# TensorE multiplies zeros in the waits of the second half's last stages, and the first half's sampled attention is placed at every fourth unit

## The chip, the cores and the metric

The program runs on the eight NeuronCores of one Trainium2 chip, four on each of two dies. Each core takes 4 of the 32 batch entries (4 x 64 = 256 tokens of 128 features) through the whole network; the cores do not talk to each other. Within a core five engines run their own instruction streams and meet only at semaphores: TensorE (PE, matmuls; its weight loads are PEld), VectorE (DVE), ScalarE (ACT), GpSimd (POOL) and SyncE (SP, which starts the DMAs). The metric is device time in microseconds of the slowest core.

## The reference

Four layers, each an attention-like part and a feed-forward part, all as `x = x + part(layernorm(x))`:

```python
x = x + topk_attention(layernorm(x), ctx)        # L0, 64 of 64 keys
x = x + lowrank_ffn(layernorm(x))                # L0
x = x + lstm_attention(layernorm(x), ctx)        # L1, a scan over the 64 steps
x = x + experts_top1(layernorm(x))               # L1, "mix4": 8 experts and a shared one
x = x + mlstm(layernorm(x), ctx, ctx)            # L2, "lstm5", ends in a norm per head ("heads5")
x = x + bit_ffn(layernorm(x))                    # L2, "ffn6": below
x = x + sampled_attention(ctx, layernorm(x))     # L3, "d7": below
x = x + experts_top2(layernorm(x))               # L3, "mix8"

def bit_ffn(x):      # both linear maps quantise their input per token to 8 bits
    h = bit_linear(x, w1)                        # 128 -> 512
    h = silu(depthwise_conv1d(h))                # 3 taps along the tokens
    return bit_linear(h, w2)                     # 512 -> 128

def sampled_attention(k, q):
    off = (q @ Wq.T + bq) @ Woff.T + boff        # 16 heads x 5 points for each query
    ix = position(off, query)                    # a fractional key index
    sk, sv = lerp(K, ix), lerp(V, ix)            # two neighbouring keys, weighted
    return softmax(Q . sk) @ sv @ Wo.T + bo
```

## The kernel before

Everything stays on the core. After layer 0 the 64 steps of the LSTM scan run one after another, and behind them the later stages work on tokens in two halves: the first half of the tokens (c = 0) goes through experts, lstm5 and ffn6 beside the scan's steps 33 to 64, the second half (c = 1, 31 of the 64 steps, 124 columns) after the scan, alone or beside the first half's sampled attention.

Each stage is a Python generator that issues its instructions and yields a unit number. After the scan two of them are merged by `side_by_side`, separately for each engine, but with the same keys: the second half's stages (`later_tensor(pe, 1)` and its twins for DVE and ACT; unit n stands at 3n) and the first half's sampled attention (`sampled_tensor(pe, 0)`, that is `d7_tensor`, and its twins; unit n stands at 5n + 15, the line of `sampled_slot`). Whichever has the lower key issues next, so this number alone sets how the attention lies among the second half's experts, norm 5, lstm5, heads5, norm 6 and ffn6. When both are through, the second half's own sampled attention follows alone, then norm 8 and mix8 on all 256 columns.

The sampled attention has 10 chunks (5 points for each of two groups of 8 heads). A chunk is: 4 matmuls that spread the key index (L1638), an absolute value on ACT (L1744), a clamp on DVE (L1707), and 16 small matmuls that sample keys and values (L1623; 32x32 each). After chunk 4 and chunk 9 DVE computes the scores (`scores`, L1684 to L1689, 4 instructions), ACT copies the values and takes the exponential (L1734, L1737), and DVE weighs and adds up the values (`weighted`, L1695 to L1700, 5 instructions). L1652 and L1654 turn and project the result.

A norm (`ln_tensor`, `ln_scalar`, `ln_vector`) is: L158 subtracts the mean on PE, L170 squares on ACT, L162 averages on PE, L172 is the square root on ACT, L175 and L180 are reciprocal and product on DVE. `alone=True` puts zero matmuls into it: `l_fill(n)` (L703) is n matmuls of 128x128 zeros by 384 columns in bf16, written to a part of PSUM bank 2 that nobody reads. The scan, norm 8 and mix8 have such fills before the change. The first half's samples are in banks 1 and 2, too.

ffn6 of the second half: L1440 turns x on PE, DVE quantises it (L1419 to L1429), L1445 turns it back, ACT copies it (L1502), L1452 multiplies by w1, ACT copies and applies the middle tap (L1506, L1509), DVE the outer taps (L1485, L1487), ACT and DVE the silu (L1512, L1490), L1458 turns, DVE quantises again, L1466 turns back, ACT copies (L1514), L1472 multiplies by w2, and DVE adds (L1495).

Of the kernel before, what the change touches and what calls it, by code (L numbers as in the profile page):

```python
# [31 lines left out]
FB = FF // 128  # L32
# [44 lines left out]
def build(nc, w, mask, out):  # L77
    ctx = ExitStack()
    with ctx:
# [9 lines left out]
        for pack, parts in PACKS.items():  # L89
            tiles[pack] = sb("pack_" + pack, [128, sum(c for _, _, c in parts)])  # L90
            loaded[pack] = sem("loaded_" + pack)
            at = 0
# [57 lines left out]
        def ln_index(c, which):  # L150
            if (c, which) == (0, 4):
                return 10
            if (c, which) == (1, 0):
                return 9
            return 5 + 5 * c + which
# [1278 lines left out]
        def b6_tensor(pe, u, c):  # L1434
            a0, a1 = RANGE_A[c]
            size = 2 * (a1 - a0)
            cols = PAIRS * size
            pe.wait_ge(ln_done, ln_index(c, 3) + 1)
            for i in range(PAIRS):
                mm = nc.tensor.transpose(ps[0:size, 4, cut(i, D)], b6_xn[:, cut(i, size)], ident)  # L1440
            mm.then_inc(b6_x_turned, 1)
            yield u["turn"]
            pe.wait_ge(b6_xq_ready, c + 1)
            for i in range(PAIRS):
                mm = nc.tensor.transpose(ps[:, 5, cut(i, size)], b6_xq[0:size, i, :], ident[0:size, 0:size])  # L1445
            mm.then_inc(b6_xq_turned, 1)
            for k in range(FB):
                yield u["up", k]
                if k == 0:
                    pe.wait_ge(b6_w_ready, 2)  # L1450
                    pe.wait_ge(b6_xqt_ready, c + 1)
                mm = nc.tensor.matmul(ps[:, 6 + k // 2, cut(k % 2, cols)], b6_w[0][:, cut(k, 128)], b6_xqt[:, 0:cols], start=True, stop=True)  # L1452
                mm.then_inc(b6_up, 1)
            for k in range(FB):
                yield u["h", k]
                if k == 0:
                    pe.wait_ge(b6_silu, c + 1)
                mm = nc.tensor.transpose(ps[:, 4, cut(k, NB)], b6_h[:, k, :], ident)  # L1458
            mm.then_inc(b6_h_turned, 1)
            for k in range(FB):  # L1460
                yield u["hq", k]
                if k == 0:
                    pe.wait_ge(b6_hq_ready, c + 1)
                    if c == 0:
                        pe.wait_ge(l_y_ready, T)
                mm = nc.tensor.transpose(ps[:, B6_TURN[c], cut(k, NB)], b6_hq[:, cut(k, 128)], ident)  # L1466
            mm.then_inc(b6_hq_turned, 1)
            for k in range(FB):
                yield u["out", k]
                if k == 0:  # L1470
                    pe.wait_ge(b6_hqt_ready, c + 1)
                mm = nc.tensor.matmul(ps[:, B6_OUT[c], 0:NB], b6_w[1][:, cut(k, 128)], b6_hqt[:, cut(k, NB)], start=k == 0, stop=k == FB - 1)  # L1472
            mm.then_inc(b6_out, 1)
# [120 lines left out]
        def d7_tensor(pe, h, c):  # L1594
# [5 lines left out]
            nc.tensor.matmul(ps[:, D7_SAMPLES, 0:D], d7_xn[:, :], v["q_w"], start=True, stop=True).then_inc(d7_qp, 1)  # L1600
            yield h + 1
            nc.tensor.matmul(ps[:, D7_MISC, D7_OFF:D7_OFF + PTS], d7_q[:, :], v["off_w"], start=True, stop=True).wait_op(d7_q_ready, c + 1, GE).then_inc(d7_off, 1)
            yield h + 3
            pe.wait_ge(d7_parts_ready, c + 1)
            for hh in range(2):
# [222 lines left out]
        def later_tensor(pe, c):  # L1828
# [4 lines left out]
            def norm(stage, which, src, cols, *weights):  # L1833
# [5 lines left out]
                if c == 0:  # L1839
                    yield from lnc_tensor(pe, u[stage], ln_index(c, which), src, cols, *weights, groups=NH if which == 2 else 1)  # L1840
                else:
                    yield from ln_tensor(pe, u[stage]["at"], ln_index(c, which), src, cols, *weights)

            yield from norm("norm4", 0, x_bt[:, :, a0:a1], na)
            if c == 0:
# [125 lines left out]

        def sampled_slot(unit):

            return 5 * (unit - SAMPLED) + 15

        def beside_slot(unit):
            return 3 * unit
# [253 lines left out]
```

## Time and profile before

| | |
|---|---|
| median of 3 runs | 535.15 us (534.6 to 536.46) |
| profiled execution | 536.32 us |
| its span, slowest core (4) | 534.8 us |
| spans of the 8 cores | 525.3 to 534.8 us |
| PE, DVE, ACT, POOL busy | 404.7, 278.0, 167.2, 50.5 us |
| mean granted TensorE clock, core 4 | 0.799 of full |

Times are microseconds from the core's first instruction. The span is what the profile covers; the profiled execution's own time is 1.5 us more. A granted clock of 1.00 is 2.4 GHz, 0.50 is 1.2 GHz; the chip grants one of the two, and each core has its own. "Idle before, releaser" in a row is the time in which an engine stood still ahead of it and whose work ended that.

In the profiled core the second half's experts begin at 374, its norm 5 at 405, lstm5 at 409.5, heads5 at 429, norm 6 at 434, ffn6 at 438, norm 7 at 458.6, the second half's sampled attention at 463, norm 8 at 486.5 and mix8 at 492.

### The profile page before, as it was taken

What the parts mean: (1) busy time and instruction counts of PE and PEld (TensorE: products, weight loads), DVE (VectorE), ACT (ScalarE), POOL (GpSimd) and SP (SyncE); (2) the same over time, 40 slices, a digit from 0 to 9 for tenths busy, and PEclk for the clock granted to TensorE, in tenths of its full rate; (3) what the DMA queues carried; (4) which work ended last, traced back from release to release, by engine and by line L of the source; (5) the groups of instructions that cost most, each with busy time, mean ns of one, the idle gap of its engine ahead of it and who ended that gap; (6) DMA issues with size and microseconds to landing.
All of it is one profiled execution on the core that took longest, in us unless ns stands there. A gap on an engine that the chain in (4) does not pass through costs nothing.

```text
span 534.8 us, 17336 instructions; the slowest of 8 cores (525.3 to 534.8 us)
## 1 busy us (share of the span) xinstructions
PE 404.7 (76%) x7374; PEld 266.6 (50%) x7374; DVE 278.0 (52%) x1049; ACT 167.2 (31%) x581; POOL 50.5 (9%) x144
## 2 busy tenths in 40 slices
PE   4568777797886887879988987886698853466697
PEld 2456434564353444456656544444587632353375
DVE  2323655334556654556765565665364476364554
ACT  2044343342221222233333233343225233353011
POOL 1530000015611000010003002000100000000000
PEclk9986866858887999988998678997587555576789
DMA  8100322222232000000000000000000000000000
GB/s 233 43 2 3 108 80 68 69 69 68 69 102 68 2 2 3 3 2 2 2 4 4 3 1 3 2 2 2 2 0 2 1 1 1 0 4 1 0 1 11
DMA packets 3820, 13.97 MB, mean 26 GB/s; under 512 B 544, under 2 KB 672, under 8 KB 3488
## 3 DMA queue, kind: packets, MB, share of 16 engines
q1 hardware_dynamic: 3744, 12.87, 8.5%
q8 instruction: 59, 0.97, 0.8%
q14 instruction: 17, 0.14, 0.1%
HBM read 12.73 MB, written 0.13 MB: 24 GB/s over the span
## 4 chain that ended last, share of the span: by engine, by line
PE 47%; DVE 27%; ACT 15%; issue 8%; DMA 2%; POOL 0%; POOLq 0%; SPq 0%; DVEq 0%; ACTq 0%
PE ps L703 5%; PE ps L709 5%; ACT l_p L772 4%; PE ps L741 3%; PE ps L721 3%; DVE l_uv L752 3%; PE ps L880 3%; DVE l_pt L761 2%; PE ps L889 2%; ACT l_tt L768 2%; PE ps L867 2%; DVE l_ct L754 2%; PE ps L292 2%; ACT l_tc L770 2%; DVE l_nmax L759 2%
## 5 line engine op out<-in xcount | busy, mean ns | idle before, releaser
L703 PE MATMUL ps<-l_fill 128*128 128x384 bf16 x248 | 61.8, 374 | 1.8 <-DVE m_l L1136 1.3
L752 DVE SCALAR_TENSOR_TENSOR l_uv<-l_tt 128x64 f32<-128x64 f32 x64 | 18.6, 291 | 44.9 <-ACT l_tt L768 44.5
L772 ACT ACTIVATE l_p<-ps,l_nmax 128x65 f32<-128x65 f32 x64 | 20.2, 316 | 59.8 <-DVE l_nmax L759 59.6
L721 PE MATMUL ps<-l_cq,l_hm 128*4 128x64 f32 x512 | 20.9, 237 | 21.3 <-DVE l_hm L757 21.2
L775 ACT ACTIVATE l_y<-ps,l_rcp 128x32 f32<-128x32 f32 x64 | 18.4, 287 | 47.2 <-PE ps L741 47.1
L703 PEld LDWEIGHTS ps<-l_fill 128*128 128x128 bf16 x248 | 21.1, 105 | 23.7 <-issue 14.5
L768 ACT ACTIVATE l_tt<-ps 128x96 f32<-128x96 f32 x64 | 16.0, 250 | 53.5 <-PE ps L709 52.6
L734 PE MATMUL ps<-l_sum,pack_lstm 128*4 128x1 f32 x512 | 13.9, 166 | 24.1 <-ACT l_p L772 23.8
L695 PE MATMUL ps<-pack_lstm,xn 128*4 128x128 f32 x512 | 30.0, 313 | 0.0
L726 PE MATMUL ps<-pack_lstm,l_hm 128*32 128x128 f32 x512 | 29.7, 308 | 0.0
L709 PE MATMUL ps<-pack_lstm,l_attn 128*4 128x128 f32 x504 | 28.6, 304 | 1.4 <-DVE l_attn L764 0.7
L731 PE MATMUL ps<-pack_lstm,l_hm 128*4 128x128 f32 x504 | 28.4, 300 | 0.0
L770 ACT ACTIVATE l_tc<-l_ct 128x4 f32<-128x4 f32 x64 | 13.1, 205 | 48.6 <-DVE l_ct L754 48.6
L760 DVE TENSOR_TENSOR l_ch<-l_cw,ps 128x256 f32<-128x256 f32 x64 | 26.9, 420 | 2.6 <-PE ps L726 2.6
L734 PEld LDWEIGHTS ps<-l_sum,pack_lstm 128*4 128x4 f32 x512 | 7.3, 85 | 41.4 <-ACT l_p L772 39.8
L764 DVE STREAM_TRANSPOSE l_attn<-l_y 128x32 f32<-128x32 f32 x64 | 13.5, 211 | 26.7 <-ACT l_y L775 26.4
L759 DVE TENSOR_REDUCE l_nmax<-ps 128x1 f32<-128x65 f32 x64 | 14.4, 224 | 22.3 <-PE ps L721 21.7
L741 PE MATMUL ps<-l_ch,l_pt 128*4 128x32 f32 x1024 | 20.6, 202 | 4.3
L175 DVE RECIPROCAL ln_r<-ln_r 128x124 f32<-128x124 f32 (+3 forms) x9 | 9.3, 1031 | 26.8 <-ACT ln_r L172 26.8
L721 PEld LDWEIGHTS ps<-l_cq,l_hm 128*4 128x4 f32 x512 | 7.3, 84 | 30.2 <-DVE l_hm L757 29.0
L232 POOL TENSOR_SCALAR lnc_y<-lnc_v 66x2 int32<-66x2 int32 (+3 forms) x7 | 1.3, 188 | 222.9 <-DVE lnc_v L221 222.9
L968 ACT ACTIVATE mx_th<-ps 128x248 f32<-128x248 f32 (+1 forms) x18 | 8.8, 486 | 42.1 <-PE ps L880 41.9
(374 smaller groups left out, 869.2 us busy)
## 6 DMA issues: line engine op xcount, KB each, us to landing
pack_moe<-in_moe SPq DMA_DIRECT2D x16, 433.0 KB, 3.4
pack_lstm<-in_lstm SPq DMA_DIRECT2D x1, 1634.5 KB, 15.4
pack_attn<-in_attn SPq DMA_DIRECT2D x1, 1048.5 KB, 8.4
pack_mid<-in_mid SPq DMA_DIRECT2D x2, 485.5 KB, 4.0
pack_mid<-in_mid SPq DMA_DIRECT2D x2, 485.0 KB, 3.7
pack_first<-in_first SPq DMA_DIRECT2D x1, 448.0 KB, 3.9
pack_ffn<-in_ffn SPq DMA_DIRECT2D x1, 402.5 KB, 9.8
out_x<-pack_first SPq DMA_DIRECT2D x1, 128.0 KB, 1.7
```

The source lines that it names most:

```text
L695: nc.tensor.matmul(g[32 * j:32 * j + B], xn[:, t:TOK:T], w_x[:, j, :], start=True, stop=False)
L703: nc.tensor.matmul(ps[:, SC, 128:128 + FILL], l_fill16[:, 0:128], l_fill16[:, 0:FILL], start=True, stop=True)
L709: mm = nc.tensor.matmul(g[32 * j:32 * j + B], l_attn[:, t - 1, 0:B], w_a[:, j, :], start=False, stop=True)
L721: mm = nc.tensor.matmul(score[32 * j:32 * j + B, 0:T], l_hm[:, cut(j, B)], l_cq[:, cut(j, T)], start=False, stop=True)
L726: mm = nc.tensor.matmul(hpart[t % 2][32 * b:32 * b + 32], l_h[:, b:b + 1].broadcast_to([128, 32]), v["wout_h"], start=True, stop=True)
L731: nc.tensor.matmul(g[32 * j:32 * j + B], l_h, w_h[:, j, :], start=False, stop=False)
L741: mm = nc.tensor.matmul(ctxt[t % 2][32 * j:32 * j + B], l_pt[:, 32 * k:32 * k + B], l_ch[:, k, cut(j, 32)], start=k == 0, stop=k == 1)
L752: nc.vector.scalar_tensor_tensor(l_uv[:, :, :], l_tt[:, 0:2, :], 1.0, l_tt[:, 2:5:2, :], ALU.add, ALU.mult).wait_op(l_tanh_ready, t + 1, G ...
L759: nc.vector.tensor_reduce(l_nmax[:, :], score, AX.X, ALU.max, negate=True).wait_op(l_scored, t + 1, GE).then_inc(l_max_ready, 1)
L760: nc.vector.tensor_tensor(l_ch[:, :, :], l_cw[:, :, :], spread(hpart[t % 2], 1, 2), ALU.add).wait_op(l_hp_ready, t + 1, GE).then_inc(l_ch_ ...
L768: nc.scalar.activation(l_tt[:, 0:3, :].rearrange("p a b -> p (a b)"), gates_of(t)[:, 0:96], ACT.Tanh, scale=0.5).wait_op(l_gates_ready, t ...
L772: nc.scalar.activation(l_p[:, :], score, ACT.Exp, bias=l_nmax[:, :], accum_out=l_sum[:, :]).wait_op(l_max_ready, t + 1, GE).then_inc(l_exp ...
```

## The change

`sampled_slot` becomes 4n + 15, so that the first half's sampled attention is issued in fewer of the second half's units and is done earlier. `ln_tensor` of the second half's norms 6 and 7 is called with `alone=True` (1 fill ahead of L162, 3 behind it, 5 behind the wait for the square root); norm 6 first waits until DVE and ACT have read the first half's samples from bank 2. In ffn6 of the second half 6 fills stand ahead of the wait for the quantised x, 4 behind the wait for ACT's copies, 4 behind the wait for the convolution, 7 ahead of the wait for the quantised h. The second half's sampled attention has 10 fills behind the projection to offsets. No other engine gets or loses an instruction. Lines from 1443 on have higher numbers in the new kernel (L1445 is L1447, L1452 L1454, L1458 L1465, L1466 L1475, L1472 L1481, L1623 L1634, L1638 L1649, L1652 L1663, L1654 L1665, L1684 L1695, L1695 L1706, L1700 L1711, L1707 L1718).

```diff
@@ b6_tensor (ffn6)
             yield u["turn"]
+            if c == 1:
+                l_fill(6)
             pe.wait_ge(b6_xq_ready, c + 1)
...
                 if k == 0:
+                    if c == 1:
+                        pe.wait_ge(b6_u_ready, FB * (c + 1))
+                        l_fill(4)
+                        pe.wait_ge(b6_conv, FB * (c + 1))
+                        l_fill(4)
                     pe.wait_ge(b6_silu, c + 1)
...
                 if k == 0:
+                    if c == 1:
+                        l_fill(7)
                     pe.wait_ge(b6_hq_ready, c + 1)
@@ d7_tensor (sampled attention), behind the matmul with off_w
+            if c == 1:
+                l_fill(10)
@@ later_tensor
-                    yield from ln_tensor(pe, u[stage]["at"], ln_index(c, which), src, cols, *weights)
+                    if which == 3:
+                        pe.wait_ge(d7_scored, 2)
+                        pe.wait_ge(d7_v_copied, 2)
+                    yield from ln_tensor(pe, u[stage]["at"], ln_index(c, which), src, cols, *weights, alone=which >= 3)
@@ sampled_slot
-            return 5 * (unit - SAMPLED) + 15
+            return 4 * (unit - SAMPLED) + 15
```

PE at the end of the second half's experts and in its norm 5 (L867 is the experts' down projection, L158 and L162 the norm, L1239 the first matmul of lstm5; the rest is the first half's attention). Before:

```order
L867 MATMUL ps<-mx_hid,pack_moe 128x124 x2
L1638 MATMUL ps<-d_ixt,d_sel 128x128 x4
L1623 MATMUL ps<-d_kvb,shared 32x32 x16
L867 MATMUL ps<-mx_hid,pack_moe 128x124 x2
L1638 MATMUL ps<-d_ixt,d_sel 128x128 x4
L1623 MATMUL ps<-d_kvb,shared 32x32 x16
L158 MATMUL ps<-pack_first 128x124
L162 MATMUL ps<-ln_q,pack_first 128x124
L1638 MATMUL ps<-d_ixt,d_sel 128x128 x4
L1623 MATMUL ps<-d_kvb,shared 32x32 x16
L1239 MATMUL ps<-pack_mid,l_xn 128x8 x2
```

The same place on PE after:

```order
L867 MATMUL ps<-mx_hid,pack_moe 128x124 x4
L1649 MATMUL ps<-d_ixt,d_sel 128x128 x4
L1634 MATMUL ps<-d_kvb,shared 32x32 x16
L158 MATMUL ps<-pack_first 128x124
L1649 MATMUL ps<-d_ixt,d_sel 128x128 x4
L1634 MATMUL ps<-d_kvb,shared 32x32 x16
L162 MATMUL ps<-ln_q,pack_first 128x124
L1634 MATMUL ps<-d_kvb,shared 32x32 x16
L1239 MATMUL ps<-pack_mid,l_xn 128x8 x2
```

Before norm 5 stood three chunks of the attention and now stand four, and a chunk that stood behind L162 is now ahead of it.

PE from heads5 over norm 6 to ffn6's first projection (L158 and L162 on l_h are heads5, the next pair norm 6). Before:

```order
L158 MATMUL ps<-l_h,pack_mid 128x124
L162 MATMUL ps<-ln_q,pack_mid 128x124
L1638 MATMUL ps<-d_ixt,d_sel 128x128 x4
L1623 MATMUL ps<-d_kvb,shared 32x32 x16
L158 MATMUL ps<-pack_first 128x124
L162 MATMUL ps<-ln_q,pack_first 128x124
L1638 MATMUL ps<-d_ixt,d_sel 128x128 x4
L1623 MATMUL ps<-d_kvb,shared 32x32 x16
L1440 MATMUL ps<-pack_first,b_xn 62x128 x2
L1623 MATMUL ps<-d_kvb,shared 32x32 x16
L1445 MATMUL ps<-pack_first,b_xq 128x62 x2
L1452 MATMUL ps<-b_xqt,pack_mid 128x124 x4
```

The same place on PE after:

```order
L158 MATMUL ps<-l_h,pack_mid 128x124
L162 MATMUL ps<-ln_q,pack_mid 128x124
L158 MATMUL ps<-pack_first 128x124
L1663 MATMUL ps<-pack_first,d_ctok 128x128
L703 MATMUL ps<-l_fill 128x384
L162 MATMUL ps<-ln_q,pack_first 128x124
L703 MATMUL ps<-l_fill 128x384 x8
L1665 MATMUL ps<-d_ctx,pack_mid 128x128
L1440 MATMUL ps<-pack_first,b_xn 62x128 x2
L703 MATMUL ps<-l_fill 128x384 x6
L1447 MATMUL ps<-pack_first,b_xq 128x62 x2
L1454 MATMUL ps<-b_xqt,pack_mid 128x124 x4
```

The chunks have gone to lstm5 and earlier; the turn of the attention's result (L1663) now stands between norm 6's two matmuls and its projection (L1665) ahead of L1440.

DVE from the end of lstm5 (L1341) over heads5 (L175, L180, L1369). Before:

```order
L1341 TENSOR_TENSOR l_h<-ps,l_n 128x124
L1707 TENSOR_SCALAR shared<-shared 128x512
L175 RECIPROCAL ln_r<-ln_r 128x124
L180 TENSOR_TENSOR hn<-ps,ln_r 128x124
L1369 SCALAR_TENSOR_TENSOR pack_first<-hn,pack_mid,pack_first 128x4x31
L1707 TENSOR_SCALAR shared<-shared 128x512
L1695 TENSOR_REDUCE d_sum<-d_sc 128x8
```

The same place on DVE after:

```order
L1341 TENSOR_TENSOR l_h<-ps,l_n 128x124
L1695 TENSOR_TENSOR shared<-ps,d_qt 128x320
L1698 TENSOR_REDUCE d_sc<-shared 128x40
L1699 TENSOR_REDUCE d_mx<-d_sc 128x8
L1700 TENSOR_TENSOR d_sc<-d_sc,d_mx 128x40
L175 RECIPROCAL ln_r<-ln_r 128x124
L180 TENSOR_TENSOR hn<-ps,ln_r 128x124
L1369 SCALAR_TENSOR_TENSOR pack_first<-hn,pack_mid,pack_first 128x4x31
L1706 TENSOR_REDUCE d_sum<-d_sc 128x8
```

The scores of the second head group stand ahead of heads5's reciprocal now (before they stood behind the quantising of x in ffn6), and what follows heads5 is the second group's weighing, before it was the first group's. On ACT the copy of values and the exponential of that group now stand ahead of heads5's square; before they stood ahead of the copy L1502 in ffn6.

## Rows read from the trace of the kernel before

**Rows 1.** The page: the head, and the granted clock in 40 slices of the span.

```profile
span 534.8 us, 17336 instructions; the slowest of 8 cores (525.3 to 534.8 us)
...
PEclk9986866858887999988998678997587555576789
```

**Rows 2.** Stretches of core 4: length, busy per engine, PEclk, DMA share, GB/s.

```profile
408.60:473.30 64.70, 37.62 (x461) 29.94 (x462) 32.43 (x92) 23.18 (x49) 0.00 (x0) 0.50 0.00 1
486.50:490.40 3.90, 3.70 (x9) 1.86 (x10) 0.42 (x1) 2.57 (x4) 0.00 (x0) 0.50 0.00 0
497.00:500.60 3.60, 1.08 (x6) 0.44 (x6) 2.58 (x13) 0.16 (x1) 0.00 (x0) 1.00 0.00 0
```

**Rows 3.** Timeline of PE, ffn6 and sampled attention: start, duration, instruction, count, idle before.

```profile
440.66 0.45 PE L1445 MATMUL ps<-pack_first,b_xq 62*128 62x62 f32 x2 [1.78 <-DVE b_xq L1429]
443.21 2.04 PE L1452 MATMUL ps<-b_xqt,pack_mid 128*128 128x124 f32 x8 [2.11 <-ACT b_xqt L1502]
...
450.37 1.09 PE L1458 MATMUL ps<-pack_first,b_h 128*128 128x128 f32 x4 [2.10 <-DVE b_h L1490]
...
468.54 0.44 PE L1606 MATMUL ps<-mx_ident,d_parts 128*120 128x128 bf16 x2 [3.43 <-DVE d_parts L1672]
469.53 1.87 PE L1638 MATMUL ps<-d_ixt,d_sel 120*128 120x128 bf16 x16 [0.55 <-ACT d_ixt L1731]
```

**Rows 4.** Timeline of PE: one form of matmul, and the fills, at either clock.

```profile
386.49 1.22 PE L880 MATMUL ps<-mx_xn,pack_moe 128*128 128x124 f32 x4
393.61 0.61 PE L880 MATMUL ps<-mx_xn,pack_moe 128*128 128x124 f32 x4
70.94 1.46 PE L703 MATMUL ps<-l_fill 128*128 128x384 bf16 x4
75.61 1.14 PE L703 MATMUL ps<-l_fill 128*128 128x384 bf16 x3
182.41 0.82 PE L703 MATMUL ps<-l_fill 128*128 128x384 bf16 x4
```

**Rows 5.** Timeline of PE, DVE and ACT, the first half's attention among other work.

```profile
403.50 0.39 PE L1638 MATMUL ps<-d_ixt,d_sel 120*128 120x128 bf16 x4
...
404.20 0.71 PE L867 MATMUL ps<-mx_hid,pack_moe 128*128 128x124 f32 x4
...
405.18 0.69 ACT L1744 ACTIVATE shared<-ps,pack_mid 128x512 f32<-128x512 f32 x1 [0.57 <-PE ps L1638]
...
426.71 0.61 PE L1638 MATMUL ps<-d_ixt,d_sel 120*128 120x128 bf16 x4
427.25 0.66 PE L1623 MATMUL ps<-d_kvb,shared 128*32 128x32 f32 x32
```

**Rows 6.** Timeline of PE, DVE and ACT, heads5 and norm 6.

```profile
428.94 0.29 DVE L1341 TENSOR_TENSOR l_h<-ps,l_n 128x124 f32<-128x124 f32 x1
430.18 0.27 ACT L170 ACTIVATE ln_q<-ps 128x124 f32<-128x124 f32 x1 [2.01 <-PE ps L158]
433.44 0.35 DVE L1369 SCALAR_TENSOR_TENSOR pack_first<-hn,pack_mid,pack_first 128x124 f32<-128x124 f32 x1
435.06 0.79 PE L162 MATMUL ps<-ln_q,pack_first 128*128 128x124 f32 x2 [0.36 <-ACT ln_q L170]
435.29 0.70 DVE L1700 TENSOR_REDUCE d_ctok<-shared 128x64 f32<-128x320 f32 x1
437.68 0.61 PE L1440 MATMUL ps<-pack_first,b_xn 128*62 128x128 f32 x2 [0.82 <-DVE b_xn L180]
```

**Rows 7.** Timeline of DVE and ACT in ffn6, the second head group's scores.

```profile
440.44 0.48 DVE L1684 TENSOR_TENSOR shared<-ps,d_qt 128x320 f32<-128x320 f32 x1
441.39 1.28 ACT L1737 ACT_TABLE_LOAD   x1
441.79 0.20 DVE L1689 TENSOR_TENSOR d_sc<-d_sc,d_mx 128x40 f32<-128x40 f32 x1
442.83 0.24 ACT L1502 COPY b_xqt<-ps 128x124 f32<-128x124 f32 x1
```

## The prediction

> **What bounds the kernel now.** I read the page first. Its clock row [rows 1] shows TensorE at about half speed in slices 31 to 35 of 40, and nowhere else for so long: that is the stretch of the change. The stretches say it exactly [rows 2]: from 408.6 to 473.3 the granted clock is 0.50, 1.2 GHz, and PE is busy for 37.62 of 64.70 us, DVE for 32.43, ACT for 23.18. No engine is full there. The time is a chain that hops from engine to engine, and PE's hops cost double. Two rows of one form give the price of the clock [rows 4]: L880 takes 1.22 us at the low and 0.61 us at the high clock, so half of a PE piece on the chain is to be had. How the clock moves is in the same view [rows 2]: it was still at 1.2 GHz from 486.5 to 490.4, where PE was busy 3.70 of 3.90 us with norm 8 and its fills, and stood at 2.4 GHz from then on; in 497.0 to 500.6 PE did only 1.08 us of work in 3.60, and behind it the clock fell. It is bought by nearly unbroken work and lost by a mostly idle stretch.
>
> Then the timeline of ffn6 [rows 3]: PE waits 1.78 us ahead of L1445, 2.11 ahead of L1452, 2.10 ahead of L1458. These waits are the room for the fills. A fill is 1.46 - 1.14 = 0.32 us at the low clock, and at the high clock about 0.82/4 = 0.2, at most [rows 4].
>
> **The change, part by part.** I walk it in order of time on core 4, as a delay against the old times.
>
> *The new place of the attention, up to lstm5's end.* A chunk costs PE 404.20 - 403.50 = 0.70 us at the high clock, and from 426.71 to 427.91 = 1.20 us at the low one, ACT 0.69 [rows 5]. Four chunks instead of three stand ahead of norm 5, where PE hardly waits: +0.7, and DVE's clamps among the experts' products some 0.3 more: +1.0. The next chunk moves between norm 5's matmuls, and ACT does two absolute values of 0.69 ahead of the square root that used to stand behind it; part of that fits into old waits: +0.8. The first group's scores now stand ahead of lstm5's gates on DVE. They take 441.99 - 440.44 = 1.55 us [rows 7], of which PE's first matmuls of lstm5 hide all but 0.4. Then lstm5, where PE is busy nearly all the time: one chunk more ahead of its picking matmuls, 1.20, and one more spreading (half a chunk) ahead, 0.57, less some 0.4 that PE used to wait: +1.3. The first group's weighing is in lstm5 now, too, but takes the place of an old wait for a clamp. Sum 1.0 + 0.8 + 0.4 + 1.3 = +3.5. Bounds: +1.5 if waits swallow more of it (only the added 1.20 and some 0.3 of DVE remain), +5 if nothing is swallowed.
>
> *heads5.* ACT's square followed lstm5's end (429.23) by 0.95 us [rows 6]. Now DVE runs the second group's scores from that end, 1.55 us, ACT their exponential, about 0.3, and only then the square: 1.85 - 0.95 = +0.9. The table load for the square root stays behind it.
>
> *norm 6.* L162 started at 435.06, 1.27 us behind the end of L1369 at 433.79 [rows 6]. Now L1663 stands ahead of it on PE and needs the second group's weighing, which DVE can only start at the end of L1369. The first group's weighing stood in the same place, with one clamp ahead of it, and ended at 435.99, 2.20 behind; without the clamp 2.0. Then L1663, about 0.35, and one fill, 0.32: L162 starts 2.7 behind, +1.4. Behind L162 eight fills and L1665 stand ahead of L1440. At the low clock the eight take 2.56 us, from about 0.6 behind L162's start, where L1440 used to start 2.62 behind L162 (437.68 - 435.06): the fills end at 3.2 and L1665 at 3.75, so +1.1. These are the places where a fill delays real work.
>
> *ffn6's entry.* Here something goes. The copy L1502 waited on ACT for the second group's exponential and a table load of 1.28 us and started at 442.83, though L1445 ended at 441.11 [rows 3, 7]. Both are done by then now, and the load for tanh falls into the convolution, on which DVE works with eight instructions. -1.7. So the first projection starts 3.5 + 0.9 + 1.4 + 1.1 - 1.7 = +5.2 late, with the clock as before.
>
> *The clock.* From L1663 to the end of the six fills behind L1440 PE has nearly unbroken work for 6.5 us, more than the 3.70 in 3.90 us that lifted the clock ahead of 490.4. I take it that it rises somewhere in there on every core: half of the remaining norm 6 fills, of L1440 and L1445, -0.7 on average, and L1452, 2.04 to about 1.0: -1.0. Behind L1452 there are eight fills in some 5 us. At the high clock these are 1.3 us of work, about as sparse as the 1.08 in 3.60 ahead of the fall. So I expect the clock to fall again before L1458, on most cores. At the low clock the same fills are twice as long, and L1458 (1.09), four fills ahead and seven behind make 4.6 us almost without a gap: on about half of the cores the clock comes back for the second turn and L1472 (2.04 like L1452), on the average -0.5, and -0.3 in norm 7. The ten fills take 3.2 us of the wait of 3.43 ahead of L1606 [rows 3] and lift the clock on a third of the cores ahead of L1638 (1.87), which otherwise gets it only by its own work: 2 us for a third, -0.7. Together -3.2. Too long a fill in norm 7 at the low clock costs 0.2 back. Bounds: 0, if zeros bring nothing here, and -6.5, if the clock stays at 1.00 from norm 6 to the last chunk (L1452, L1458, L1466, L1472 3.1; both norms 0.9; the rest of the attention 2.5).
>
> Here the Trainium skill can be weighed. TensorE: Matmul & The Clock Gate, section "HAM oscillation — how this bites in real kernels", says that a clock released by one burst is taken back when the wait behind it is long, so that each burst starts slow again. The fall behind 497.0 to 500.6 agrees. By the rule taken alone, the four-fill bursts would hold nothing, and the sum would be only the gain around norm 6 and L1452.
>
> *The sum.* +5.2 - 3.2 + 0.2 = +2.2 us for a typical core. The time is that of the slowest of eight, and each has its own phase of rises and falls: old spans ran from 525.3 to 534.8 [rows 1], so the slowest is one whose clock pays least; +0.4. From the profiled execution's 536.32 us that gives 538.9; it lay 1.2 us above the median of the runs, so 537.7 against 535.15, +0.5%.
>
> **The rivals.**
>
> *The clock stays up (faster).* One mechanism: fills and real work keep PE so busy from norm 6 to the attention that the clock never falls from about 445 to 476. It pays all of -6.5, and with it go most of the fills that delay real work in norm 6, another -0.9: 5.2 - 7.4 = -2.2, so 533 us. It decides at the convolution, where 1.3 us of fills meet 5 us: if that stretch reads 1.00, this one wins. For it speaks that the scan and mix8 hold the clock with fills; against it the fall at 500.6. 0.27.
>
> *The attention's new place costs little (no change).* If waits absorb it, lstm5 ends +1.5 instead of +3.5, and the rest is as forecast: +0.2 to +0.6, 535.5 us. For it: PE waits 27 of 64.7 us in the stretch. Against it: lstm5, where the chunks go, has few of these waits, while heads5 and norm 6, where they come from, hid them for nothing. 0.18.
>
> *The fills do not lift the clock.* The change then does not do what it says: the clock reads 0.50 to about 473 as before, and all of +5.2 with 0.2 to 0.6 of overlong fills remains: 541 us. Against it is the rise at 490.4 with fills of the same zeros. 0.10.
>
> **How the numbers follow.** Forecast 0.45, the rivals 0.27, 0.18 and 0.10. About 0.3% (1.6 us) is what a measurement of this kernel can tell from no change: 533.5 to 536.8 is the same. The forecast's own range is 536 to 540, and a seventh of it falls into no change. Faster: the first rival, 0.26 of its 0.27 and a little of the second, 0.27. Same: 0.18 of the second and some of the forecast, 0.2. Slower: 0.53. The range from 532 to 541 takes in the first rival's 533 and ends at the third's time.
>
> **What would show it.** In the profile after: L162 of norm 6 starts 2.7 us behind L1369's end (1.27 before), with PE idle until DVE's L1711; ACT's square in heads5 stands 1.85 us behind lstm5's end; L1454 starts 0.4 us or less behind ACT's copy, and the table load is gone from ahead of it; L1454 takes 1.0 us; the clock is back at 0.50 between it and L1465; lstm5's end, 429.23 before, comes about 3.5 us later. The forecast is wrong if the clock reads 1.00 throughout the convolution, or if lstm5 ends less than 2 us later.

## The result and the profile after

The changed kernel takes 539.25 us (median of 6 runs, 538.28 to 540.98); the kernel before, run beside it, 534.92 us (6 runs, 534.17 to 536.46). The ratio is 1.0078 with a 95% interval of 1.0056 to 1.01, so it is slower by 0.8%. The forecast was 537.7 us, with a range of 532 to 541 and the highest chance on slower.

The page of the kernel after: head, PE's busy time, the granted clock in 40 slices, and the group of the fills (busy us, mean ns of one, idle time ahead).

```profile
span 539.4 us, 17440 instructions; the slowest of 8 cores (528.0 to 539.4 us)
...
PE 417.6 (77%) x7423; PEld 271.8 (50%) x7423; DVE 278.1 (52%) x1049; ACT 167.9 (31%) x581; POOL 50.9 (9%) x144
...
PEclk9977665858697999988997685996588557986789
...
L703 PE MATMUL ps<-l_fill 128*128 128x384 bf16 x297 | 75.4, 383 | 5.0 <-DVE b_h L1496 1.8
```

Against [rows 1], slices 34 to 36 (about 445 to 485 us), which read 5, 5 and 7, now read 7, 9 and 8: TensorE ran at the high clock in a larger part of them, and e4 below shows that the zeros do it. And still the kernel is slower. The stage times say where the time went. The table is worked out from DVE's and PE's timelines: starts on each core, counted from the same core's start of the second half's experts (L180 to `mx_xn`), as a mean over the eight cores. Counted so, the scan, which ends at another time on each core and each run, drops out. One execution of each kernel was traced, so the table compares one with one.

| us from the experts' start | before | after | difference | forecast |
|---|---|---|---|---|
| norm 5's result (L180 to `l_xn`) | 34.1 | 35.4 | +1.3 | +1.8 |
| lstm5's end (L1341) | 54.1 | 57.9 | +3.8 | +3.5 |
| heads5's last (L1369) | 58.3 | 62.8 | +4.5 | +4.4 |
| norm 6's result (L180 to `b_xn`) | 62.1 | 67.7 | +5.6 | +5.8, less the clock |
| turn of x (L1440) | 62.5 | 69.1 | +6.6 | +6.9, less the clock |
| first projection (L1452, now L1454) | 68.0 | 72.8 | +4.8 | +5.2, less the clock |
| turn of h (L1458, now L1465) | 75.2 | 79.3 | +4.1 | |
| norm 7's result | 87.2 | 90.2 | +3.0 | |
| parts turned (L1606, now L1617) | 93.4 | 95.7 | +2.3 | |
| norm 8's result | 117.0 | 119.4 | +2.4 | +2.2 |
| the end (last L958) | 156.2 | 159.7 | +3.5 | +2.2 |

The path up to the first projection, timelines of core 4 in the kernel after: PE first, then DVE from lstm5's end to norm 6, then ACT in heads5.

```profile
438.40 0.76 PE L158 MATMUL ps<-pack_first 128*128 128x124 f32 x2 [2.86 <-DVE pack_first L1369]
440.04 0.45 PE L1663 MATMUL ps<-pack_first,d_ctok 128*128 128x128 f32 x1 [0.88 <-DVE d_ctok L1711]
440.27 0.53 PE L703 MATMUL ps<-l_fill 128*128 128x384 bf16 x1
440.59 0.63 PE L162 MATMUL ps<-ln_q,pack_first 128*128 128x124 f32 x2
441.01 2.77 PE L703 MATMUL ps<-l_fill 128*128 128x384 bf16 x8
443.57 0.64 PE L1665 MATMUL ps<-d_ctx,pack_mid 128*128 128x128 f32 x2
444.00 0.63 PE L1440 MATMUL ps<-pack_first,b_xn 128*62 128x128 f32 x2
444.43 1.19 PE L703 MATMUL ps<-l_fill 128*128 128x384 bf16 x6
447.01 0.30 PE L1447 MATMUL ps<-pack_first,b_xq 62*128 62x62 f32 x2 [1.39 <-DVE b_xq L1429]
447.75 1.86 PE L1454 MATMUL ps<-b_xqt,pack_mid 128*128 128x124 f32 x8 [0.44 <-ACT b_xqt L1511]
...
432.50 0.29 DVE L1341 TENSOR_TENSOR l_h<-ps,l_n 128x124 f32<-128x124 f32 x1
432.70 0.48 DVE L1695 TENSOR_TENSOR shared<-ps,d_qt 128x320 f32<-128x320 f32 x1
437.69 0.35 DVE L1369 SCALAR_TENSOR_TENSOR pack_first<-hn,pack_mid,pack_first 128x124 f32<-128x124 f32 x1
439.20 0.69 DVE L1711 TENSOR_REDUCE d_ctok<-shared 128x64 f32<-128x320 f32 x1
442.62 0.28 DVE L180 TENSOR_TENSOR b_xn<-ps,ln_r 128x124 f32<-128x124 f32 x1
...
434.44 0.26 ACT L170 ACTIVATE ln_q<-ps 128x124 f32<-128x124 f32 x1
434.71 1.28 ACT L172 ACT_TABLE_LOAD   x1
```

The new wait is in the second PE row: PE idles 0.88 us for L1711, the second group's weighing, and L162 starts 2.55 us behind the end of L1369 (440.59 - 438.04; 1.27 before, [rows 6]). `b_xn` is ready at 442.90, but L1440, queued behind eight fills and L1665, starts at 444.00. The wait of L1452 for the second group's exponential [rows 3, 7] has become 0.44 us.

The clock from there to the attention's chunks, as stretches of the same core (length, busy us with counts for PE, PEld, DVE, ACT and POOL, then PEclk, DMA share and GB/s):

```profile
444.50:447.90 3.40, 1.57 (x10) 0.85 (x9) 2.24 (x8) 0.26 (x1) 0.00 (x0) 1.00 0.00 0
447.90:451.40 3.50, 2.89 (x12) 1.86 (x12) 0.86 (x3) 2.18 (x8) 0.00 (x0) 0.51 0.00 0
451.40:454.80 3.40, 1.06 (x6) 0.42 (x6) 2.38 (x7) 2.15 (x3) 0.00 (x0) 1.00 0.00 0
454.80:458.20 3.40, 3.23 (x11) 1.63 (x11) 2.20 (x6) 0.00 (x0) 0.00 (x0) 0.50 0.00 0
458.20:471.80 13.60, 7.95 (x53) 5.08 (x54) 4.89 (x17) 4.86 (x9) 0.00 (x0) 1.00 0.00 1
471.80:478.70 6.90, 6.55 (x198) 5.01 (x199) 3.38 (x9) 5.05 (x8) 0.00 (x0) 0.51 0.01 2
```

It swings between 2.4 and 1.2 GHz, and with bad luck for the real work. In the third stretch, with the clock up, PE has mostly fills to do, 1.06 us in 3.40, and behind it the clock falls. The fourth holds L1465 and the seven fills behind it at the low clock, 3.23 us of work in 3.40, and behind it the clock comes back. So the clock is up in the end of the convolution, in which PE has no real work, and down for the matmul behind it. Five cores kept the high clock through L1454 (1.12 to 1.13 us), as core 0 here, whose L1465 is at the low one; three, core 4 among them, had lost it by then (1.86 to 1.95 us).

```profile
443.94 1.12 PE L1454 MATMUL ps<-b_xqt,pack_mid 128*128 128x124 f32 x8 [0.44 <-ACT b_xqt L1511]
450.19 1.09 PE L1465 MATMUL ps<-pack_first,b_h 128*128 128x128 f32 x4
```

What the prediction left as it was is mix8. There before and after run the same instructions, yet its time from norm 8's result to the end went from 39.2 to 40.3 us on the mean. The clock in it, before on core 0, before on core 4, and after on core 1:

```profile
494.30:501.10 6.80, 4.34 (x23) 2.79 (x22) 5.16 (x29) 0.80 (x2) 0.00 (x0) 1.00 0.01 2
501.10:507.90 6.80, 3.96 (x11) 2.24 (x12) 2.75 (x8) 0.00 (x0) 0.00 (x0) 0.50 0.00 0
507.90:532.20 24.30, 23.77 (x103) 17.81 (x101) 13.92 (x23) 4.78 (x8) 0.00 (x0) 1.00 0.00 1
```

```profile
491.70:500.60 8.90, 4.47 (x24) 2.91 (x24) 6.60 (x35) 0.80 (x2) 0.00 (x0) 1.00 0.01 2
500.60:510.80 10.20, 9.12 (x21) 5.47 (x21) 3.06 (x6) 0.60 (x2) 0.00 (x0) 0.50 0.00 0
510.80:532.20 21.40, 20.89 (x90) 15.83 (x89) 12.04 (x20) 4.17 (x7) 0.00 (x0) 1.00 0.01 1
```

```profile
496.70:505.10 8.40, 4.47 (x24) 2.91 (x24) 6.13 (x34) 0.80 (x2) 0.00 (x0) 0.99 0.00 0
505.10:515.30 10.20, 8.74 (x20) 5.37 (x20) 3.44 (x7) 0.60 (x1) 0.00 (x0) 0.50 0.00 0
515.30:537.00 21.70, 21.05 (x91) 15.93 (x90) 12.20 (x21) 4.18 (x7) 0.00 (x0) 1.00 0.00 1
```

At its start, where DVE and ACT pick the experts, PE has 4.3 to 4.5 us of work in 7 to 9, and the clock falls. Either it is low for 6.80 us, in which PE works for 3.96, and mix8 takes 37.9 us; or for 10.20, in which PE works for 8.7 to 9.1, and it takes 40.3 to 40.5. Before, cores 0 to 3 had the short one and cores 4 to 7 the long one; after, seven of the eight had the long one (core 4 took 39.7).

### The profile page after: what moved, and what is told of

The parts are those of the page before. It is cut to its first block, busy times and chain, and to the rows that moved or that the text cites. A ratio compares the mean times of both kernels' runs of the same rounds, so it can differ in the third digit from the quotient of the medians.

```text
span 539.4 us, 17440 instructions; the slowest of 8 cores (528.0 to 539.4 us)
## 1 busy us (share of the span) xinstructions
PE 417.6 (77%) x7423; PEld 271.8 (50%) x7423; DVE 278.1 (52%) x1049; ACT 167.9 (31%) x581; POOL 50.9 (9%) x144
## 4 chain that ended last, share of the span: by engine, by line
PE 49%; DVE 26%; ACT 15%; issue 7%; DMA 2%; POOL 0%; POOLq 0%; SPq 0%; DVEq 0%; ACTq 0%
PE ps L703 6%; PE ps L709 5%; ACT l_p L772 3%; PE ps L741 3%; PE ps L721 3%; PE ps L880 3%; DVE l_uv L752 3%; PE ps L889 3%; PE ps L867 2%; DVE l_pt L761 2%; ACT l_tt L768 2%; DVE l_ct L754 2%; DVE l_tt L753 2%; ACT l_tc L770 2%; DVE l_nmax L759 2%
## 5 line engine op out<-in xcount | busy, mean ns | idle before, releaser
L703 PE MATMUL ps<-l_fill 128*128 128x384 bf16 x297 | 75.4, 383 | 5.0 <-DVE b_h L1496 1.8
L703 PEld LDWEIGHTS ps<-l_fill 128*128 128x128 bf16 x297 | 26.8, 108 | 31.7 <-issue 21.3
L726 PE MATMUL ps<-pack_lstm,l_hm 128*32 128x128 f32 x512 | 31.1, 321 | 0.0
L731 PE MATMUL ps<-pack_lstm,l_hm 128*4 128x128 f32 x504 | 30.2, 316 | 0.0
L175 DVE RECIPROCAL ln_r<-ln_r 128x124 f32<-128x124 f32 (+3 forms) x9 | 9.3, 1030 | 27.5 <-ACT ln_r L172 27.5
L968 ACT ACTIVATE mx_th<-ps 128x248 f32<-128x248 f32 (+1 forms) x18 | 8.8, 487 | 40.8 <-PE ps L880 40.6
```

The source lines that it names most:

```text
L703: nc.tensor.matmul(ps[:, SC, 128:128 + FILL], l_fill16[:, 0:128], l_fill16[:, 0:FILL], start=True, stop=True)
L726: mm = nc.tensor.matmul(hpart[t % 2][32 * b:32 * b + 32], l_h[:, b:b + 1].broadcast_to([128, 32]), v["wout_h"], start=True, stop=True)
L731: nc.tensor.matmul(g[32 * j:32 * j + B], l_h, w_h[:, j, :], start=False, stop=False)
```

## Experiments

All ratios are to the kernel before, timed beside the experiment, with the 95% interval. That kernel took 534.68 us beside e1 to e4, 536.29 beside e5 to e8 and 535.31 beside e9 to e12, so between these groups the ratios compare, and not the times. Stage times are means over cores as in the table. The first four runs ask how much is the place and how much the fills: by my theory the place costs what the sum says and the fills earn part of it back; by the rival the place is nearly free and the fills do the harm. The others ask what mix8 gives back, and what a better version looks like.

**e1_slot4**: the new place alone, in the kernel before.

```diff
-            return 5 * (unit - SAMPLED) + 15
+            return 4 * (unit - SAMPLED) + 15
```

> The kernel before with sampled_slot at 4n + 15 alone, without a single new fill or wait. Theory A (the attention's new place costs some 5 us up to ffn6's entry, and the fills give back a part through the clock): no clock is gained, so this is slower than the changed kernel, 539.5 to 541 us against 535 of before; lstm5 ends 3.5 to 4.5 us later and the clock stays at 0.50 from norm 5 to the sampled attention. Rival B (the place is free, and the fills that stand in the way of real work cost the 4 us): within 0.3% of before, 534 to 536.

538.18 us, ratio 1.0074 (1.0048 to 1.01). The place alone is as slow as the whole change, though 1.3 us below the 539.5 to 541 that I had expected, and the rival's 534 to 536 is out. Its delays: +3.6 at lstm5's end, +5.1 at norm 6's result and at L1440, +3.5 at the first projection, +3.7 at norm 8's result, +2.7 at the end: mix8 was 1.0 shorter than before, its clock low for 6.9 us or less on every core. (Cores 4 and 7 fell for 6.8 us too, but later in mix8, which took 39.2 on them.) Core 0 from lstm5 to norm 7 is at 1.2 GHz throughout:

```profile
416.00:470.00 54.00, 25.57 (x268) 19.92 (x257) 26.32 (x74) 17.57 (x39) 0.00 (x0) 0.50 0.00 1
```

**e2_fills_slot5**: all new fills, the old place. The first half's samples are still being read in norm 6 there, so the fills of norm 6 and the six behind L1440 write to bank 7, and the wait for the samples stands ahead of those in the convolution.

```diff
-            return 4 * (unit - SAMPLED) + 15
+            return 5 * (unit - SAMPLED) + 15
-                l_fill(6)
+                l_fill(6, 7)
...
+                        pe.wait_ge(d7_scored, 2)
+                        pe.wait_ge(d7_v_copied, 2)
                         pe.wait_ge(b6_u_ready, FB * (c + 1))
```

> The changed kernel's fills with the attention in its old place, 5n + 15. The fills of norm 6 and the six ahead of the quantised x go to a free part of PSUM bank 7, since bank 2 still holds samples there; the wait for the samples to be read stands ahead of the four fills in ffn6. Theory A: the fills' gain without the place's price, 531 to 533.5 us, ffn6's first projection at the high clock. Rival B (fills cost): 537 to 540. Rival C (fills neither cost nor gain, the clock falls back too soon): 534 to 536.

535.53 us, 1.0022 (0.9999 to 1.0044): no gain, where I had expected 531 to 533.5. By stages: +1.4 at L1440 (fills in front of real work), -0.8 at norm 8's result, so 2.2 us were gained by the clock, and +0.4 at the end, because mix8 took 40.4 to 40.6 us on every core. By the stages the fills won 0.8 us up to mix8 and mix8 lost 1.2.

**e3_no_norm6_fills**: the change without norm 6's nine fills.

```diff
-                    yield from ln_tensor(pe, ..., alone=which >= 3)
+                    yield from ln_tensor(pe, ..., alone=which >= 4)
```

> The changed kernel without the nine fills of norm 6 (norm 7's stay). Theory A: the nine fills cost 0.7 to 1.4 us of delay ahead of L1440 and bring the clock up for L1454, about 1.3 us; without them the time moves by less than 1 us either way, 538.5 to 540, and L1454 takes 2.0 us again. Rival B (fills that stand in the way are the loss): 537 or less.

539.94 us, 1.0101 (1.0071 to 1.013), against 1.0078 for the whole change, with intervals that overlap. L1454 takes 2.04 us on all eight cores, as expected. L1440 came 1.3 us earlier than in the change, the first projection 1.1, but norm 7's result only 0.7 and norm 8's 0.5: these fills cost about 1.3 us in front of L1440 and earn back 0.8 later. They are nearly a wash.

**e4_thin_fills**: all fills of the change, 8 columns wide instead of 384.

```diff
-                nc.tensor.matmul(ps[:, SC, 128:128 + FILL], l_fill16[:, 0:128], l_fill16[:, 0:FILL], ...)
+                nc.tensor.matmul(ps[:, SC, 128:128 + width], l_fill16[:, 0:128], l_fill16[:, 0:width], ...)
```

> The changed kernel with its 41 new fills 8 columns wide instead of 384: the same instructions and waits, hardly any work in them. Theory A: it is the work that lifts the clock, so this is as slot 4 alone, 539.5 to 541 us, 0.50 up to the sampled attention; the fills' delay ahead of L1440 is gone (some 1 us less) against e1 no difference. Rival D (the clock has nothing to do with the fills' work, the extra waits alone set the time): as the changed kernel, 539.2, with the same clock rises.

540.49 us, 1.0118 (1.008 to 1.0155). Its stages are e1's within 0.3 us, L1440 at 67.9 (67.6 in e1), norm 8's result at 120.9 (120.7). The clock on core 3 from norm 6 to the parts of the attention, and norm 6's last eight fills and L1454 there:

```profile
437.00:471.00 34.00, 15.22 (x96) 12.28 (x96) 15.22 (x45) 9.86 (x21) 0.00 (x0) 0.50 0.00 1
```

```profile
439.56 0.27 PE L703 MATMUL ps<-l_fill 128*128 128x8 bf16 x3
440.31 0.27 PE L703 MATMUL ps<-l_fill 128*128 128x8 bf16 x5 [0.49 <-ACT ln_r L172]
...
445.46 2.04 PE L1454 MATMUL ps<-b_xqt,pack_mid 128*128 128x124 f32 x8 [0.44 <-ACT b_xqt L1511]
...
456.47 1.09 PE L1475 MATMUL ps<-pack_first,b_hq 128*128 128x128 f32 x4 [2.59 <-DVE b_hq L1429]
```

As many instructions, 0.54 us of work in place of 2.77, and no lift. It is their work that moves the clock; and L1440's delay is 5.3 us here against 6.6 with the wide fills, so it is their work that delays.

**e5_before_hold8**: the kernel before, with more fills in mix8 where it picks the experts. Its answer is about mix8 alone.

```diff
-                    l_fill(6)
+                    l_fill(14)
                     pe.wait_ge(m_shifted, 1)
-                    l_fill(4)
+                    l_fill(11)
...
+                    if second and c == 1:
+                        l_fill(11)
                     down(0)
```

> The kernel before with more fills in mix8's routing: 14 and 11 where 6 and 4 stood, and 11 more ahead of the first down projection. Theory A (mix8 takes 37.9 us on some cores and 40.5 on others of one run by where the clock falls in the routing, and nothing else): the clock stays at 1.00 from norm 8 to the end, mix8 takes 35 to 36.5 us on all cores and the spread between cores goes; the slowest core gains 4 us, 529.5 to 532. Rival E (mix8's length comes from something else, such as bank or DVE contention with the fills): no gain, 535 to 537.

533.06 us, 0.9931 (0.991 to 0.9952), a gain of 3.2 us in the medians; I had expected 4 us and 529.5 to 532. Mix8 took 36.2 us on seven cores and 37.5 on one. On core 3:

```profile
493.30:502.00 8.70, 7.81 (x46) 4.89 (x46) 6.43 (x34) 0.80 (x2) 0.00 (x0) 1.00 0.01 2
502.00:512.00 10.00, 9.94 (x45) 6.76 (x44) 5.75 (x11) 1.79 (x3) 0.00 (x0) 1.00 0.00 1
```

7.81 us of work in 8.70, where it was 4.47 in 8.90, and the fall is gone. The stages ahead of mix8 are 0.2 to 0.7 us later than in the kernel before, mix8 is 2.8 us shorter (36.4 against 39.2), so the gain that the stages show, 2.2 us at the end, is all there.

**e6_after_hold8**: the changed kernel with these fills in mix8.

```diff
@@ mix8, in the changed kernel
-                    l_fill(6)
+                    l_fill(14)
...
+                        l_fill(11)
```

> The changed kernel with the same more fills in mix8. Theory A (a part of what the change's fills gained is given back in mix8, because the earlier rise of the clock puts its fall into the longer of two patterns): mix8 takes the same as in the kernel before with these fills, so the difference between the two is only what the stages ahead show, +2.4 us: 532 to 534.5. Rival E: 539 or more.

536.87 us, 1.0012 (0.9988 to 1.0036); I had expected 532 to 534.5. Cores 0 to 3 had mix8 in 36.2 to 37.5 us, as foreseen, cores 4 to 7 in 39.4 to 41.0. The clock of core 6 in mix8:

```profile
500.00:505.00 5.00, 4.96 (x26) 2.78 (x25) 3.17 (x13) 0.00 (x0) 0.00 (x0) 0.81 0.00 0
505.00:515.00 10.00, 10.00 (x37) 6.76 (x37) 5.06 (x9) 1.79 (x3) 0.00 (x0) 0.81 0.01 2
```

A clock of 0.81 stands on all four cores of that die and on none of the other. On cores 0 to 3, which kept 1.00, the time from the experts' start is 156.1 to 157.1 us, against 152.4 to 154.2 for the same four cores of e5. So with mix8 held in both the change still costs 3.0 us on the mean: 2.3 at norm 8's result, near the table's 2.4 (the place less the clock's gain), and 0.7 in mix8, which two of the four cores of e6 entered at the low clock. The other nine executions of e6, 535.63 to 539.29 us, have no trace, so how much of the missed 532 to 534.5 is the 0.81 stays open.

**e7_slot5_hold8**: e2 and these fills, so the new fills at the old place with mix8 held.

```diff
@@ mix8, in e2
-                    l_fill(6)
+                    l_fill(14)
...
+                        l_fill(11)
```

> The changed kernel's fills with the attention in its old place, 5n + 15 (those of norm 6 and of x in bank 7), and the same more fills in mix8. Theory A: the 0.8 us that these fills gain up to norm 8 is no longer given back: 0.5 to 1.2 us faster than the kernel before with more fills in mix8, 529 to 531. Rival C (the fills bring nothing at all): the same as that kernel.

532.35 us, 0.9915 (0.9879 to 0.9952). All cores have mix8 in 36.2 us; norm 8's result comes at 116.1 (117.0 before). In the stages the 0.8 us that e2 won and lost are kept. I had expected 529 to 531, and against e5, whose interval overlaps, the medians do not show the gain.

**e8_late_hold8**: e7 without norm 6's fills and the six behind L1440.

```diff
-            if c == 1:
-                l_fill(6, 7)
...
-                    yield from ln_tensor(pe, ..., alone=which >= 3, bank=7 if which == 3 else SC)
+                    yield from ln_tensor(pe, ..., alone=which >= 4)
```

> As the kernel with the old place and more fills in mix8, but without the fills of norm 6 and the six ahead of the quantised x, so that no fill stands ahead of real work in norm 6. Theory A: the 1.4 us of delay ahead of L1440 goes, and so does the high clock in ffn6's first projection (1 us); the rest, norm 7 and the attention, keeps its gain: within 0.6 us of that kernel, either way. Rival F (the clock has to be up early for the later fills to pay): 1 us or more slower than that kernel.

531.48 us, 0.9903 (0.9865 to 0.9941), the lowest ratio of all, though the intervals of e7 and e5 overlap with it. Here L1440 stays at 62.4 (62.5 before), and norm 8's result comes at 115.7, 1.2 us earlier than before. How the late fills work, in PE's timeline of core 1:

```profile
447.27 0.80 PE L1667 MATMUL ps<-d_ctx,pack_mid 128*128 128x128 f32 x2 [1.99 <-ACT d_ctx L1764]
447.86 2.77 PE L703 MATMUL ps<-l_fill 128*128 128x384 bf16 x8
450.42 1.06 PE L1467 MATMUL ps<-pack_first,b_h 128*128 128x128 f32 x4
451.27 1.98 PE L703 MATMUL ps<-l_fill 128*128 128x384 bf16 x7
454.24 0.63 PE L1477 MATMUL ps<-pack_first,b_hq 128*128 128x128 f32 x4 [0.99 <-DVE b_hq L1431]
```

From 447.27 to 453.2 PE has no gap, and L1477 runs in 0.63 us (1.09 at the low clock in e4, where it is L1475).

**e9_slot4_old_tail**: the place once more, with units 15 and later of the attention at their old place.

```diff
-            return 5 * (unit - SAMPLED) + 15
+            return (4 if unit - SAMPLED < 15 else 5) * (unit - SAMPLED) + 15
```

> The attention's chunks and the first group's scores and weighing at 4n + 15, its last units (the second group's scores and weighing, turn, projection, add) at 5n + 15 as before; no new fills. Theory A (chunks cost 3.6 us in lstm5; the last units cost 1.5 us in heads5 and norm 6 and give 1.6 back in ffn6's entry): lstm5 ends 3.5 us late as with slot 4 alone, norm 6's result and ffn6's first projection both 3.5 us late, so the same time as slot 4 alone, 537.5 to 539. Rival G (the second group's place is the loss, the chunks are hidden): 534.5 to 536.

539.04 us, 1.0068 (1.0046 to 1.009). Delays: +3.8 at lstm5's end, at norm 6's result, at the first projection and at norm 8's. This splits the place: all of it that lasts arises up to lstm5's end, where the chunks stand in the way. The last units cost 1.5 us in heads5 and norm 6 (e1 goes from +3.6 to +5.1 there) and save 1.7 in ffn6's entry (from +5.1 to +3.5), so they are about even.

**e10_conv_hold**: e7 with three more fills behind each of the first three parts of the convolution, to hold the clock there.

```diff
+                        for kk in range(1, FB):
+                            pe.wait_ge(b6_conv, FB * c + kk)
+                            l_fill(3)
                         pe.wait_ge(b6_conv, FB * (c + 1))
```

> The kernel with the attention in its old place, all the change's fills and more fills in mix8, and 9 more fills in the convolution, three behind each of its first three parts. Theory A (the change's eight fills are too few to hold the clock over the convolution): where the clock is up in L1452 it now stays up through L1458 and L1466, 1 to 2 us gained, 529.5 to 531.5; on cores that come in low, three fills take longer than a part and some of it is lost. Rival H (the clock falls there whatever is added): the same as without them or 1 us slower.

533.68 us, 0.9965 (0.9941 to 0.9989), not the 529.5 to 531.5 expected. L1458's twin came 1.9 us later than in e7 (78.3 against 76.4), and the clock fell anyway. PE's timeline of core 1, and the stretch from its L1456 on:

```profile
446.24 0.80 PE L1672 MATMUL ps<-d_ctx,pack_mid 128*128 128x128 f32 x2 [1.62 <-ACT d_ctx L1769]
446.82 4.29 PE L703 MATMUL ps<-l_fill 128*128 128x384 bf16 x17
450.95 0.60 PE L1472 MATMUL ps<-pack_first,b_h 128*128 128x128 f32 x4
...
442.30:449.20 6.90, 5.08 (x19) 3.31 (x20) 4.83 (x14) 3.20 (x10) 0.00 (x0) 0.53 0.00 0
```

The fills meant for the parts are queued on PE behind the attention's projection, which waits for ACT's copy until 446.24. By then the convolution is nearly over, and all 17 run in one block in front of L1472. Holding the clock through this gap by fills alone needs them where PE is free, and at the old place PE's queue isn't free in time.

**e11_late_hold8_slot6**: e8 with the attention at every sixth unit.

```diff
-            return 5 * (unit - SAMPLED) + 15
+            return 6 * (unit - SAMPLED) + 15
```

> The fastest so far (old place, no fills ahead of ffn6's first projection, more fills in mix8) with the attention at 6n + 15. If the place costs because chunks crowd lstm5, one step the other way takes more of them out of it: lstm5 ends 1 to 2 us earlier, but the last chunks and the second group's scores move into ffn6, where the second half's own attention waits for them: 530 to 533, either side. If the place is only a matter of norm 6 and heads5, no change in lstm5.

532.55 us, 0.9956 (0.9938 to 0.9975). The other way along the same axis: lstm5 ends 1.8 us earlier than in e8 (52.1 against 54.0), the first projection starts 2.8 earlier, but the turn of h comes 1.2 later (76.6 against 75.4), and the end 1.2 later. The intervals of the two ratios overlap by a hair. What is taken out of lstm5 comes back in ffn6.

**e12_norm7_on**: e8 without ffn6's 4, 4 and 7 fills; norm 7's and the ten are left.

```diff
-                        pe.wait_ge(b6_u_ready, FB * (c + 1))
-                        l_fill(4)
-                        pe.wait_ge(b6_conv, FB * (c + 1))
-                        l_fill(4)
...
-                        l_fill(7)
```

> The fastest so far without the 15 fills in ffn6, so that of the change's fills only those of norm 7 and the ten ahead of the sampled attention's turn are left. Theory A (most of the gain that can be kept is the clock in the attention, the fills in ffn6 bring it up for L1472): 0.5 to 1.5 us slower than with them, 532 to 533, and L1472 takes 2.05 us again. Rival (the fills in ffn6 are worth nothing): the same, 531.5.

533.36 us, 0.9971 (0.9951 to 0.9991). Norm 7's result comes at 87.4 (86.2 in e8), the end at 153.2 (151.9). The fifteen fills of ffn6 are worth 1.2 to 1.3 us, the clearest gain among the new ones; the intervals of e8's and e12's ratios lie apart, too.

## Why the prediction was right, and where it missed

The sign and the large terms up to norm 8 came out as worked on the mean of the cores, and the time fell into the range, 1.6 us above the forecast. Some sizes were off, and one step was missing.

*The place.* Forecast +3.5 at lstm5's end, measured +3.8 (and +3.6, +3.8 in e1 and e9). Within it the split was off: up to norm 5's result it was +1.3, not +1.8, and lstm5 added 2.5, not 1.7. PE, busy nearly without a break there, absorbed less than I took it to; the estimates of "waits swallow this" were too kind in the full stage and too harsh in the loose one. That the two errors cancelled in the sum is luck.

*heads5*: +0.7 for a forecast of +0.9; on core 4 the square starts 1.65 us behind lstm5's end, forecast 1.85.

*norm 6.* Forecast +1.4 ahead of L162: measured +1.1 at its result, of which e1 has 0.8 without any fill, so the one fill costs 0.3, its own 0.32. The eight fills and L1665: forecast +1.1, measured +0.9 (L1440 was 0.4 us behind `b_xn` before, and is 1.4 behind it now; the same 0.4 in e1).

*ffn6's entry.* Forecast -1.7. From L1445 to L1452 it was 2.6 us on the mean and is 0.9 in e1, where no clock helps: exactly so.

*The clock.* Forecast -3.2 in five parts. Against e1, the same place without fills, the delay goes from +1.5 at L1440 to -1.3 at norm 8's result: the clock earned 2.8. From L1440 to the first projection 0.2, where 0.7 was forecast for this and norm 6 together: the rise comes late, at 444.50 on core 4. From the first projection to the turn of h 0.6 (forecast 1.0; three of eight cores had lost the clock at L1454). Over the second turn to the second projection 0.5 (0.5). From there to norm 7's result 0.6 (0.3). From that to the end of the attention 0.9 (0.7). That the clock would be at 1.2 GHz again for L1465 held: 1.06 to 1.09 us on seven cores, 0.86 on the eighth. And e4 shows that the gain is due to the fills' work, against the rival "the fills do not lift the clock". One size was off: eight fills at the high clock were put at 1.3 us, though the 0.2 for one gives 1.6, and core 0 takes 0.81 for four of them (445.68).

Two more figures of the prediction do not follow. Slice 31 of [rows 1] reads 7, so the slow stretch begins with slice 32. And a seventh of the forecast's 0.45 in "same" leaves about 0.49 for slower and 0.23 for same, not 0.53 and 0.2.

*The step that was missing* is the sum's last: the delay at norm 8 was carried to the end as it stood, as though mix8 took its old time. On the mean it took longer. Its clock falls at its start, for longer or shorter. Kernels without new lifts had the short fall on most cores (6.9 us or less on all cores of e1, six of e4, five of e9 and four of before), those with them the long one, 10.2 us (all of e2 and e3, seven of the change). That costs +1.1 on the mean, and against e1 2.1 of the 2.8 us that the fills had earned. In e5, e7 and e8, which have work there, mix8 takes 36.2 us with either history ahead of it (37.5 on one core of e5), so the give-back is in mix8's clock and not in its instructions. Why early lifts lead to the long fall was not isolated: in before, after, e1 to e4 and e9 it goes with a rise 0.8 to 1.9 us ahead of norm 8's result, the short one with a rise less than that ahead or behind it, but no run moved that alone. It could have been seen: the trace of before holds both cases, core 0 with 37.9 and core 4 with 40.5 us, and the prediction rests on core 4, which had the long fall already.

For the same reason the mean is not the whole account of the slowest core. The +1.1 comes from cores 0 to 3 (+2.3 to +2.6 each). On cores 4 to 7, which had the long fall before, mix8 took 0.1 to 0.8 less; there the delay at norm 8's result was +1.6 to +3.7, and on core 4, on which the sum was walked, +3.4 at norm 8 and +2.6 at the end, for a forecast of +2.2. From the experts' start the last core ended at 156.7 before and at 160.3 after, +3.6. Both had the long fall, so for the slowest core the miss can as well be read as a delay ahead of norm 8, and one traced execution of each kernel does not decide between the readings.

The arithmetic of the remainder: the medians differ by 4.33 us, the forecast by 2.55. Of the 1.8 between, 1.1 is mix8 on the mean, 0.2 the stages up to norm 8, and some 0.5 are left over: for the slowest core I had allowed 0.4, and between the table's end and the medians lie 0.8 (4.33 - 3.5). What those 0.8 are is not shown. The same difference is 0.8 in e1, 2.1 in e3 and e4, 0.3 in e9 and -1.6 in e6, so a remainder of half a microsecond means nothing.

*The rivals.* "The clock stays up" failed at the convolution, where I had put its decision: the clock fell there or earlier on seven of eight cores, on core 4 behind 1.06 us of work in 3.40. On core 7 it stayed up for the 6.2 us from L1454's start to L1465's and fell 0.3 us later. "The place costs little" fell with e1 and e9. The Trainium skill's rule weighed there (TensorE: Matmul & The Clock Gate, section "HAM oscillation — how this bites in real kernels") agrees with the fall in that stretch; that bursts hold nothing was too strong here, as the stretch 458.20 to 471.80 stayed at 2.4 GHz with 7.95 us of work in 13.60.

## What to carry to other kernels

Move work for its cost in the stage it goes to, not for the waits in the stage it leaves: here 3.6 to 3.8 us were paid up to lstm5's end, where TensorE is full, and the 1.7 us that left ffn6's entry only made up for 1.5 that the same move added in heads5 and norm 6. Put fills only where the engine would otherwise stand and nothing real queues behind them (ffn6's second half, 1.2 us; mix8's choice of experts, 2.8 us), and not between a norm's matmuls and what waits for its result. And price a change of the clock up to the end of the kernel on all cores: here the kernels with new lifts had the long fall in mix8 on 23 of 24 cores and those without on 9 of 32, so a gain can be given back in instructions that were never touched.

## What the runs showed of the hardware

Three things I had not expected. First, the two lengths of one fall in mix8, 6.80 and 10.20 us, with the same instructions, worth 2.4 to 2.6 us (37.9 against 40.3 to 40.5). Second, zeros in bf16 lift the clock when they are 384 columns wide and don't when they are 8 wide, in the same number (e4).

Third, the 0.81 of e6 on one die, a level besides the two named at the start, with TensorE busy for 14.96 of 15.00 us on core 6. Of the traced runs only e6 fell into it, while e5, e7, e8 and e10 to e12 kept 1.00 in mix8 with the same fills, so what tips it was not found. The Trainium skill (TensorE: Matmul & The Clock Gate, Part 1) tells of a peak-current limiter that takes a whole die to 13/16 of the clock, 1.95 GHz, once three of its cores run dense matmuls. 13/16 is 0.8125; the trace agrees in the level and in that it took all four cores of a die, and e5, e7 and e8 show that as dense a stretch on all cores can also pass without it (PE busy for 14.5 to 15.00 us from 500 to 515).
